# Decay rows computed two chunks ahead, and an accumulator opened by a copy, in a fused scan and feed-forward layer

**Profile.** One profiled execution on the slowest core, in us unless ns is written; L12 is line 12 of the kernel. 1 busy time (PEld: TensorE's weight loads), 2 busy tenths in 40 slices (PEclk: granted clock), 3 DMA queues, 4 the chain that ended last, 5 costly groups with the idle time before them and its releaser, 6 DMA issues.

```text
span 6791.0 us, 49950 instructions; the slowest of 8 cores (6691.9 to 6791.0 us)
## 1 busy us (share of the span) xinstructions
PE 3565.1 (52%) x16269; PEld 1534.1 (23%) x16543; DVE 2342.7 (34%) x2847; ACT 964.8 (14%) x2059; POOL 288.1 (4%) x551
## 2 busy tenths in 40 slices
PE   1111124223631299999999996112211792948654
PEld 0000011001210044444444442000000341313221
DVE  5555542212455411111111112543455332323322
ACT  3444430000112310000000001111211000000000
POOL 0000010000000000000000000000000210111100
PEclk9999996556755599999999997555555896968776
DMA  4444459997111111111111111132111664545443
GB/s 87 89 88 88 89 81 125 123 124 109 59 62 44 50 41 56 56 56 59 60 60 59 60 56 37 50 79 70 50 50 50 186 180 112 155 109 152 124 116 81
DMA packets 413911, 574.26 MB, mean 85 GB/s; under 512 B 34201, under 2 KB 329693, under 8 KB 403421
## 3 DMA queue, kind: packets, MB, share of 16 engines
q0 software_dynamic: 76384, 234.93, 20.9%
q1 hardware_dynamic: 337278, 336.13, 17.0%
HBM read 638.05 MB, written 167.77 MB: 119 GB/s over the span
## 4 chain that ended last, share of the span: by engine, by line
PE 47%; DVE 23%; issue 7%; DMA 7%; ACT 6%; another core or an unknown queue 5%; SPq 4%; DVEq 1%; ACTq 0%; POOL 0%; POOLq 0%
PE pd L1158 14%; PE pu L928 13%; PE pg L935 13%; DMA ep<-x_dram 4%; DVE statc L412 3%; DVE vq L1025 3%; DVE btmp L1023 3%; PE pq L1003 2%; PE pz L657 2%; SPq L994 2%; DVE vq L1027 2%; SPq L1042 1%; DMA vq<-v_dram 1%; DVE pd L1103 1%
## 5 line engine op out<-in xcount | busy, mean ns | idle before, releaser
L1158 PE MATMUL pd<-wdsl,v2sl 128*128 128x512 bf16 x4014 | 970.8, 405 | 429.1 <-DMA v2sl<-v_dram 351.8
L928 PE MATMUL pu<-uT_s,wslab 128*128 128x512 bf16 x4014 | 901.4, 379 | 5.1 <-ACT uT_s L877 0.8
L935 PE MATMUL pg<-uT_s,gslab 128*128 128x512 bf16 x4014 | 899.8, 379 | 4.3
L950 DVE SCALAR_TENSOR_TENSOR vtmp<-pu,wsupT,silb 128x1024 f32<-128x1024 f32 x128 | 164.3, 1284 | 1550.3 <-ACT silb L944 1550.3
L1158 PEld LDWEIGHTS pd<-wdsl,v2sl 128*128 128x128 bf16 x4096 | 418.9, 103 | 980.9 <-issue 692.3
L1003 PE MATMUL pq<-vq,h_s 128*128 128x256 bf16 x512 | 189.5, 372 | 845.6 <-DMA vq<-v_dram 765.5
L1166 DVE TENSOR_TENSOR acc<-acc,pd 128x512 f32<-128x512 f32 x512 | 352.1, 688 | 694.2 <-PE pd L1158 694.2
L928 PEld LDWEIGHTS pu<-uT_s,wslab 128*128 128x128 bf16 x4096 | 401.0, 98 | 485.6 <-issue 3.5
L935 PEld LDWEIGHTS pg<-uT_s,gslab 128*128 128x128 bf16 x4096 | 400.8, 98 | 483.3
L469 PE MATMUL pp<-w4b,wzT_s 128*128 128x4 bf16 x1792 | 63.4, 166 | 656.3 <-DVE wzT_s L458 656.3
L1023 DVE TENSOR_TENSOR btmp<-vq 128x8192 bf16<-128x8192 bf16 x48 | 212.4, 4425 | 555.5 <-ACT vq L1007 551.3
(11 more groups left out here) (150 smaller groups left out, 2321.1 us busy)
## 6 DMA issues: line engine op xcount, KB each, us to landing
v2sl<-v_dram SPq DMA_DIRECT2D x128, 512.0 KB, 8.1
v2sl<-v_dram POOLq DMA_DIRECT2D x128, 512.0 KB, 12.1
wzT_s<-xfull POOLq DMA_DIRECT2D x112, 512.0 KB, 5.1
G<-xown SPq DMA_DIRECT2D x32, 1024.0 KB, 6.8
wup_bf<-wupT POOLq DMA_DIRECT2D x16, 2048.0 KB, 189.1
wgate_bf<-wgateT POOLq DMA_DIRECT2D x16, 2048.0 KB, 512.8
wslab<-wup_bf SPq DMA_DIRECT2D x512, 64.0 KB, 2.1
gslab<-wgate_bf SPq DMA_DIRECT2D x512, 64.0 KB, 2.0
```

The lines of the kernel that those rows point to most:

```text
L928: last = pe.matmul(pu[par][:, s * 512:(s + 1) * 512], wslab[w % 2][:, c * 256 + jj * 128: c * 256 + (jj + 1) * 128], uT_s[:, c * T + hh * ...
L935: last = pe.matmul(pg[par][:, s * 512:(s + 1) * 512], gslab[w % 2][:, c * 256 + jj * 128: c * 256 + (jj + 1) * 128], uT_s[:, c * T + hh * ...
L950: m_stt_prev = DV.emit(lambda dv, jc=jc, par=par: dv.scalar_tensor_tensor(vtmp2[:, :], pu[par][:, :], wsupT[:, jc:jc + 1], silb2[:, :], AL ...
L1158: last = pe.matmul(pd[par][:, :], v2sl[sp_][:, jj * T + tch * 128: jj * T + (tch + 1) * 128], wdsl[sp_][:, jj * 512:(jj + 1) * 512], start ...
```

**Starting point.**

| what | us |
|---|---|
| time, median of 2 runs | 6864.84 (6723.55 and 7006.13) |
| time of the profiled execution | 6792.9 |
| its span, slowest core | 6791.0 |
| TensorE busy (matmul) | 3565.1 |
| VectorE busy | 2342.7 |
| ScalarE busy | 964.8 |
| loop over 16 chunks, first decay row to last store | about 1010 to 1952 |
| down projection, first memset to the end | 5295.5 to 6791.0 |

**Computes.**

```python
x = L0_attn_x                                   # 1 x 16384 x 2048, f32
x = x + attn(layernorm(x), W, lam_logit, eta, gamma, beta)
x = x + ffn(layernorm(x), ...)

def attn(x, W, lam_logit, eta, gamma, beta):
    lam = sigmoid(lam_logit)                    # 4 decays
    z = einsum('btd,ed->bte', x, W)
    m = gated_scan(lam, z)                      # m_t[d,k] = lam[k] * m_{t-1}[d,k] + z_t[d]
    h = z + einsum('btdk,k->btd', m, eta)
    return gamma * (h - mean(h)) * rsqrt(var(h) + 1e-5) + beta

def ffn(x, ...):                                # hidden 2048, inner 8192
    x = fwht(x * SU_ug) / 64
    x = silu(x @ W_gate.T * s_gate) * (x @ W_up.T * s_up)
    x = fwht(x * SU_dp) / 64
    return x @ W_down.T * s_down
```

**Patch.** Two edits. The decay rows of chunk `j + 2` are now emitted after both halves of chunk `j` and ahead of its statistics, with those of chunks 0 and 1 ahead of the loop; before, those of chunk `j` were emitted at its start, behind the tail of chunk `j - 1`. In the down projection the memset of the accumulator is gone, and in the first group of each quarter the addition to the accumulator is a copy into it.

```diff
-        for j in range(TC):
-            b = j % 2
-            if j >= 2:
-                DV.wait(PE, m_hmm_par.get(b, 0))
-            DV.wait(DV, DV.n)
-            DV.emit(lambda dv, j=j: dv.tensor_scalar_add(a4t[:, :], grid4_s[:, :],
-                                                         128.0 * j + 1.0))
+        def emit_amc(jc):
+            bc = jc % 2
+            if jc >= 2:
+                DV.wait(PE, m_hmm_par.get(bc, 0))
+            DV.wait(DV, DV.n)
+            DV.emit(lambda dv, jc=jc: dv.tensor_scalar_add(a4t[:, :], grid4_s[:, :],
+                                                           128.0 * jc + 1.0))
             DV.wait(DV, DV.n)
             mx_ = DV.emit(lambda dv: dv.tensor_scalar(
                 a4t[:, :], a4t[:, :], scol[0:4, 1:2], None, ALU.mult))
             AC.wait(DV, mx_)
             my_ = AC.emit(lambda ac: ac.activation(a4t[:, :], a4t[:, :], AF.Exp))
             DV.wait(AC, my_)
-            m_amc[b] = DV.emit(lambda dv, b=b: dv.tensor_scalar(
-                amc[b][:, :], a4t[:, :], scol[0:4, 2:3], None, ALU.mult))
+            m_amc[bc] = DV.emit(lambda dv, bc=bc: dv.tensor_scalar(
+                amc[bc][:, :], a4t[:, :], scol[0:4, 2:3], None, ALU.mult))
+
+        emit_amc(0)
+        emit_amc(1)
+        for j in range(TC):
+            b = j % 2
             for hh in range(2):
...
+            if j + 2 < TC:
+                emit_amc(j + 2)
             sp = 8 * (j % 2)
             AC.wait(DV, m_hev)
...
-            m_accz = DV.emit(lambda dv, ap=ap: dv.memset(accs[ap][:, :], 0.0))
...
-                PE.wait(DV, m_accz)
...
-                    madd = DV.emit(lambda dv, tch=tch, par=par, ap=ap: dv.tensor_add(
-                        accs[ap][:, tch * 512:(tch + 1) * 512],
-                        accs[ap][:, tch * 512:(tch + 1) * 512], pd[par][:, :]))
+                    if sg == 0:
+                        madd = DV.emit(lambda dv, tch=tch, par=par, ap=ap: dv.tensor_copy(
+                            accs[ap][:, tch * 512:(tch + 1) * 512], pd[par][:, :]))
+                    else:
+                        madd = DV.emit(lambda dv, tch=tch, par=par, ap=ap: dv.tensor_add(
+                            accs[ap][:, tch * 512:(tch + 1) * 512],
+                            accs[ap][:, tch * 512:(tch + 1) * 512], pd[par][:, :]))
```

**Effect.** The edit saved 0.82% of the run time.

The ratio of the kernel after to the kernel before is 0.9918, with a 95% interval of 0.989 to 0.9946: 0.8% faster, which is about 55 us of 6727. The median of all 29 runs of after is 6930.47 us against 6736.4 us of all 26 runs of before; these two can't be compared, since in many executions of either kernel the cores of one die ran at a lower granted clock and took some 4% longer, as cores 0 to 3 did in the profiled execution of after (6930.47 us), so what follows goes by the runs within 1.5% of the fastest, with medians of 6666.3 us after (9 runs) and 6727.2 us before (15 runs), and by cores 4 to 7 of that execution.

What follows compares the result with a forecast made beforehand. It took the own-row load to bound 8 chunks, the vector tail the other 8, and memset waits the down projection. Gains of 27 + 26, about 53 us or 0.8%, gave 6720 us, range 6650 to 6840.

Steps and rivals of the forecast that it cites:

- Nothing in the first 8 chunks: Chunk loop: in 8 chunks VectorE waits 354.5 us for the own-row load, which sets the pace; no gain counted.
- About 27 us, perhaps 29, in the late 8 chunks: Chunk loop, remaining 8 chunks: copy of h starts 3.4 us earlier each, about 27 us, first perhaps 2 us more.
- the predicted 3.4: Each late chunk: copy of h could start near 1697.6 instead of 1700.98, 3.4 us less.
- the sum: Whole kernel: 27 us from the chunk loop plus 26 from the down projection, about 53 us or 0.8%.
- It put the delay on ScalarE: Late chunks: ScalarE's eviction of the first half's projection stands behind the exponential, which stands behind the whole vector tail.
- About 26 us in the down projection: TensorE's three memset waits, 9.6 us each, 28.8 in all, shrink to ordinary 0.9 us waits; about 26 us go.
- the slab waits would not take any of it: Down projection: later long waits for slabs are timed from TensorE's own progress and move with it.
- The other side: Decay block delays statistics in 16 chunks, 22 us, copy still waits, memset time becomes slab wait; ends near 6815 us.

**Why the prediction was right, and what it named only in part.**

**The measured outcome and its main cause.** The kernel is 0.8% faster (ratio 0.9918, 0.989 to 0.9946) because TensorE no longer waits for VectorE's long blocks in two places, in about equal parts. In the last 8 of the 16 chunks the products for h waited until VectorE's tail of the chunk before was over; these chunks take 260.9 instead of 292.2 us. In the down projection TensorE waited for a memset three times; it takes 1370.5 instead of 1398.9 us. Each half made alone gave its own part: with the earlier decay rows alone the ratio was 0.9961 and the late chunks took 260.6 us, with the copy alone it was 0.9964 and the down projection took 1369.3 us.

**Nothing in the first 8 chunks.** The prediction said that the load of the chunk's own rows sets the pace there. It held: 650.2 us before, 651.4 after, with VectorE's wait for the load up from 350.3 to 382.0 us on the same core. With the DMAs that cast the weights issued only after the loop, in both kernels, the load landed in 8.8 us instead of 80.0, and then the same edit took 23.3 us off these chunks. The Trainium skill ("DMA: Bandwidth & Descriptors", section "Queues, rings and completion order") says that each DMA engine takes turns, packet by packet, between the queues that have work. The trace agrees that the two queues share the engines, and turns of a packet each would give no even share of the time here: between 1060 and 1600 us the casting queue had 92.0% of the engines' time with 2088 packets and the load's queue 8.2% with 1728.

**About 27 us, perhaps 29, in the late 8 chunks.** Measured 31.3, or 3.9 a chunk, against the predicted 3.4. Three terms of the sum were right: from the eviction of the first half to the copy of h 3.6 us when nothing is in the way (3.6 in the chunk shown), the decay rows still costing 1.4 us (1.4 after), and VectorE free at about the right time (the copy started 0.2 us after its last addition in the chunk shown; of the 28 late chunks behind the first, on cores 4 to 7, it was VectorE that came last in 8, by up to 1.2 us). The first late chunk gained 4.8 us and the other seven 3.6 to 4.7, in medians over the cores; 2 us more had been allowed for the first. The last two chunks have no rows left to compute in their tails and gained no more than the others, 4.0 and 3.8; on two of the four cores VectorE stood idle for 2 us before the last chunk's first copy. One part was in the sum without being named: the 3.6 us were read where the products for h ran at a granted clock of 0.73, while those that the change moves had run at 0.50. From their start to the copy it is now 2.3 instead of 3.1 us in the mean, so some 0.8 of the 3.9 us a chunk came with the clock.

**Where the prediction named only part of the mechanism.** It put the delay on ScalarE: the eviction stands behind the exponential. That is so, but to undo it alone is not enough. With only ScalarE's exponential put behind its eviction, and the rows computed by VectorE behind the tail as before, the late chunks gained 7.2 us of the 31: the eviction ran 2.5 us earlier, and TensorE then waited 3.11 us, until 1697.08, for decay rows that ended at 1696.94. The products for h needed both inputs, and both hung on the same tail. The Trainium skill ("PSUM — Partial Sum Buffer", section "Engine vs sequencer instructions") calls the queues of ScalarE and VectorE strictly first in, first out; the traces agree: with the old order the eviction started only 0.2 us behind the exponential's start, 2.7 us after the projection was over, and with the order changed 0.15 us after it.

**About 26 us in the down projection.** Measured 28.4 in the change and 29.6 with the copy alone, as differences of medians over the cores. TensorE's waits for VectorE are 25.9 us shorter on the core that was read in both traces (52.3 and 26.4), which is the forecast, and the 64 copies cost 692 ns each where the additions cost 688, as forecast. That the slab waits would not take any of it held but for a few us: over the cores they are 340.9 to 351.8 us before and 349.2 to 353.3 after. What the sum left out is TensorE's clock. Behind each memset wait of 9.6 us the first matmuls took about 632 ns instead of 379, 7.9 us in all on that core, and with the waits this went too: the matmuls' busy time fell from 904.6 to 897.2 us. So the waits were priced right and one term, 7 to 8 us of the clock, was missing. That the whole came out only 2 to 4 us above the forecast, and not 7, is in part luck: the slab waits are some us longer, but they differ as much between kernels that both keep the memset, and whether the edit lengthened them is not shown.

**The other side.** The way to a slower kernel was that the decay block delays every chunk's statistics while the copy still waits. The block did move into that place and did cost 1.4 us there, but the copy, which had waited 3.9 us for TensorE's products, now waited 0.6 at most in the late chunks but the last, so the block's time was paid out of that gap. It was paid with little to spare: where the products ran fastest, the copy waited for VectorE instead.

**The time.** Predicted 6720 us within 6650 to 6840; measured 6666.3 us in the median, inside the range and near its low end. The gain of 53 us is near the measured 55; the base that the sum stands on, 6720 + 53 = 6773, between 6723.55 and the profiled 6792.9, was high: the kernel before has 6727.2.

**What to carry to other kernels.**

An engine that works in program order makes every small instruction behind a long block as late as the block; a value that depends only on the loop's index can be computed ahead of the block, and it helps in full only if all inputs of the waiting product are freed together (3.9 us a chunk here, against 0.9 with one of them freed). Before counting such a gain once per iteration, look which iterations end on something else: here half of them ended on a load, and gave nothing until that load was fast. An accumulator opened by a copy costs next to nothing where the first addition ran anyway (692 against 688 ns); the gain is the wait for the memset (9.6 us), not its busy time (6.9 us), and one of the four memsets had been free. A wait of TensorE can cost more than its own length: ask at what clock the matmuls behind it ran.

**What the runs showed of the hardware that was not expected.**

One queue's long casting DMAs took nearly all of the DMA engines' time from a plain load. While casts of 2048 KB each were under way, q0 had 92.0% and q1 8.2% of the engines' time, and a load of 1024 KB took 80.0 us to land instead of 8.8. The packets of the two differed in size: 54.66 MB in 2088 packets is 26 KB each, 12.58 MB in 1728 is 7.3 KB. From these rows a packet of the casting queue held an engine for about 3.8 us (0.92 x 16 x 540 / 2088) and one of the other for about 0.4, and of both there were nearly as many; that fits turns of one packet each. That the packet size is the cause was not tested.

TensorE's granted clock was lower behind the longer idle time in both places that the change touched. In the down projection it was 0.59 in the 7 us behind a wait of 9.6 us, and 1.00 in the same 7 us without the wait. In the chunk loop it was so too: before, the products for h of the first half ran after 3.93 us of idle time at 0.50 of full speed, which is 1.2 GHz. Windows (span of the window, busy us and count of each engine, granted clock, DMA share, GB/s):

```profile
1697.80:1700.98 3.18, 3.15 (x7) 0.54 (x8) 0.00 (x0) 0.00 (x0) 0.00 (x0) 0.50 0.99 307
```

After, the same products ran after 1.41 us of idle time, in part at the other level, 2.4 GHz:

```profile
1685.10:1687.45 2.35, 2.30 (x7) 0.51 (x8) 2.15 (x2) 0.00 (x0) 0.00 (x0) 0.77 0.01 3
```

From the first of these products to the copy of h it is 2.30 us instead of 3.15. Over the late chunks behind the first the mean is 2.28 instead of 3.10, so some 0.8 of the 3.9 us that each late chunk gained came with the clock. The idle time just ahead does not settle the clock alone: on cores 4 to 7 of after the six products ran behind the same 1.41 us at 0.71 to 1.00, and took 2.3 to 1.8 us. Where they ran at 1.00, VectorE came last in all but two chunks, and the copy started 0.3 to 1.3 us behind them.
